# Four of five means from GpSimd sums, the SwiGLU-output norm behind the output projection, score groups and attention work reordered

## The diff under test

GpSimd adds the two chunks of the squares or of the values for the first norm, the SwiGLU-output norm and the layer norm's mean and variance; TensorE then takes each of these means from the one summed chunk. The norm of x1 keeps its two-chunk mean. The SwiGLU-output norm's product moves from the score groups to the place behind the output projection, with its result in bank 7 instead of bank 3; ScalarE's squares and high parts for it come behind the exponentials, and VectorE's low parts and Newton steps behind the residual. The up product now also waits for that norm's factor. The first V product moves from between the attention groups to the place behind the norm of x1. Scores 12 to 15 come directly behind the second attention group, the first down product one step earlier, and the Q and K projections have the layer norm's mean between them. On VectorE the first norm comes ahead of the second residual, and the relu behind the numerators. The last rounds (drain) keep the two-chunk means. Cut to its core:

```diff
+                    pool.tensor_tensor(h1[:, 0, :], h1[:, 0, :], h1[:, 1, :], ALU.add).then_inc(n1_sum.sem, 1)
+
+                def sum_g(b):
+                    pool.wait_ge(n3_act.sem, n3_act.at(b, 1))
+                    pool.tensor_tensor(sq3[:, 0, :], sq3[:, 0, :], sq3[:, 1, :], ALU.add).then_inc(n3_sum.sem, 1)
+
+                def sum_x(b):
+                    pool.wait_ge(x4_dve.sem, x4_dve.at(b))
+                    pool.tensor_tensor(adapt_h[:], x3[:, 0, :], x3[:, 1, :], ALU.add).then_inc(n4_sum.sem, 1)
+
+                def sum_square_x(b):
+                    pool.wait_ge(n4_act.sem, n4_act.at(b, 1))
+                    pool.tensor_tensor(sq4[:, 0, :], sq4[:, 0, :], sq4[:, 1, :], ALU.add).then_inc(n4_sum.sem, 1)
+
                 def low_part(n):
                     _, hi, lo = raw[n]
                     pool.wait_ge(w_hi.sem, n + 1)
+                            if nxt and c == 2:
+                                sum_a(nxt)
                             if starts(f) and c in (1, 3):
+                        sum_x(g)
+                    if f:
+                        sum_g(f)
+                    if g:
+                        sum_square_x(g)
                         layer_out(g)
 
                 def adapter_weights(b):
+                def mean_of_sum(at, total):
+                    return pe.matmul(at, mean_w[:], total, start=True, stop=True)
+
+                def norm_a(b, summed=False):
                     pe.wait_ge(n1_act.sem, n1_act.at(b, 1))
-                    mean(bank[4][:, 0:T], h1).then_inc(n1_pe.sem, 1)
-
-                def project_qk(b):
+                    if summed:
+                        pe.wait_ge(n1_sum.sem, n1_sum.at(b, back=2))
+                        mean_of_sum(bank[4][:, 0:T], h1[:, 0, :]).then_inc(n1_pe.sem, 1)
+                    else:
+                        mean(bank[4][:, 0:T], h1).then_inc(n1_pe.sem, 1)
+                def project_qk(b, only=(0, 1)):
                     pe.wait_ge(n1_dve.sem, n1_dve.at(b))
...
                     for x, done in ((0, q_mm), (1, k_mm)):
+                        if x not in only:
+                            continue
...
+                def norm_g(b, g=None):
+
+                    if starts(b):
+                        pe.wait_ge(hyper_ev.sem, by_act(NHY - 1) + 1)
+                    if g:
+                        pe.wait_ge(n4_dve.sem, n4_dve.at(g, 2))
+                    pe.wait_ge(n3_sum.sem, n3_sum.at(b))
+                    for t in range(TT):
+                        mm = pe.matmul(bank[7][:, t:t + 1], sq3[:, 0, t * P:(t + 1) * P], mean_w[:, 0:1], start=True, stop=True)
+                    mm.then_inc(n3_pe.sem, 1)
...
                     if n == 0:
                         if starts(b):
                             pe.wait_ge(w_lo.sem, 20)
                         pe.wait_ge(n3_lo.sem, n3_lo.at(b))
+                        if not last:
+                            pe.wait_ge(n3_dve.sem, n3_dve.at(b))
                         if b.follows():
                             pe.wait_ge(n4_dve.sem, n4_dve.at(b, 2, back=1))
...
                 def mlp_down(b, t):
                     pe.wait_ge(u_dve.sem, u_dve.at(b))
-                    pe.wait_ge(qT_dve.sem, qT_dve.at(b))
+                    pe.wait_ge(qT_dve.sem, qT_dve.at(b, t + 1))
                 def ln_mean(b):
-                    pe.wait_ge(x4_dve.sem, x4_dve.at(b))
-                    mean(bank[7][:, 0:T], x3).then_inc(n4_pe.sem, 1)
+                    pe.wait_ge(n4_sum.sem, n4_sum.at(b, 1))
+                    mean_of_sum(bank[7][:, 0:T], adapt_h[:]).then_inc(n4_pe.sem, 1)
 
                 def ln_var(b):
-                    pe.wait_ge(n4_act.sem, n4_act.at(b, 1))
-                    mean(bank[6][:, 0:T], sq4).then_inc(n4_pe.sem, 1)
+                    pe.wait_ge(n4_sum.sem, n4_sum.at(b, 2))
+                    mean_of_sum(bank[6][:, 0:T], sq4[:, 0, :]).then_inc(n4_pe.sem, 1)
...
                         if nxt and c == FC:
                             if f:
                                 pe.wait_ge(g_dve.sem, g_dve.at(f, 7))
-                            norm_a(nxt)
+                            norm_a(nxt, summed=f is not None)
+                        if g and c == FC + 1:
+                            mlp_down(g, 0)
...
                             hyper_product(8 + RUN1.index(c))
-                    if g:
-                        mlp_down(g, 0)
                     if a:
                         for h in range(0, 3):
                             scores(a, h)
@@ -803,43 +857,45 @@
                     if a:
                         for h in range(3, 5):
                             scores(a, h)
-                    if f:
-                        norm_g(f)
                     for t in range(4):
                         if a:
-                            if t == 2 and f:
-                                pe.wait_ge(n3_dve.sem, n3_dve.at(f))
                             if t == 0:
                                 for h in range(5, 8):
                                     scores(a, h, nxt)
-                            elif t == 3 and nxt:
-                                project_v(nxt, 0)
+                            if t == 2 and f:
+                                pe.wait_ge(x2_dve.sem, x2_dve.at(f))
                             attend(a, t)
+                            if t == 1:
+                                for h in range(12, 16):
+                                    scores(a, h)
                         if starts(a):
                             hyper_product(4 + t)
                         if starts(f) and t >= 2:
                             hyper_product(12 + t)
                         if g and t < 3:
                             (y_turn, adapter_down, adapter_up)[t](g)
-                        if a and t < 2:
-                            for h in range(4 * t + 8, 4 * t + 12):
+                        if a and t == 0:
+                            for h in range(8, 12):
                                 scores(a, h)
 
                     if nxt:
-                        project_qk(nxt)
+                        project_qk(nxt, (0,))
                     if g:
                         ln_mean(g)
+                    if nxt:
+                        project_qk(nxt, (1,))
                     if a:
                         if starts(a):
                             pe.wait_ge(wo_in.sem, 16)
                         project(a)
+                    if f:
+                        norm_g(f, g)
                     if g:
                         ln_var(g)
-                    if nxt and not a:
-                        project_v(nxt, 0)
                     if a:
                         norm_f(a)
                     if nxt:
+                        project_v(nxt, 0)
                         project_v(nxt, 1)
                     if f:
                         for n in range(8):
...
                     for c in range(FC + 1):
+                        if a and c == FC:
+                            max_row_out(a)
+                        if f and c >= 1:
+                            act_high(f, c - 1)
                         if f and c < FC:
                             silu(f, c)
                         if nxt and c == 1:
                             square_a(nxt)
                         if f and c == 2:
                             bias_x1(f)
-                        if a and c == FC:
-                            max_row_out(a)
-                        if f and c >= 1:
-                            act_high(f, c - 1)
...
                                 if h == H - 1:
                                     den_guess(a, 0)
                                 exps(a, h)
-                            if f and h == 1:
-                                square_g(f)
-                            if f and h == 5:
-                                guess_g(f)
-                            if f and h in (7, 11):
-                                hi_g(f, (h - 7) // 4)
...
                     if f:
-                        keep_x2(f)
+                        square_g(f)
+                        for c in range(DC):
+                            hi_g(f, c)
                     if a:
                         den_guess(a, 1)
                     if nxt:
@@ -1179,6 +1231,8 @@
                         square_x(g)
                     if a:
                         square_f(a)
+                    if f:
+                        guess_g(f)
                     if g:
                         guess_x(g)
                     if a:
@@ -1193,6 +1247,8 @@
                             gelu(f, n)
                         if nxt and n == 1:
                             copy_v(nxt)
+                        if f and n == 3:
+                            keep_x2(f)
                         if a and n == 2:
                             hi_f(a)
 
...
                     dve.tensor_tensor(h1[:], x_in[:], wide(bank[4][:, 0:T]), ALU.mult).then_inc(n1_dve.sem, 1)
+
```

(79 more changed lines are left out.)

## The program it belongs to

```python
x = x + alpha_a * attention(gamma_a * rms(x) + beta_a)        # 16 heads of 16
h = gamma_f * rms(x) + beta_f
x = x + alpha_f * ((silu(h @ gate.T) * (h @ hidden.T)) @ out.T + out_b)
h = x * (scale * rsqrt(mean(x * x, -1) + eps))
val, gate = split(h @ up_w.T)
x = act_quant(val * gelu(gate)) @ ternary(down_w).T + x
x = x + relu(x @ (Wd + dWd).T + bd) @ (Wu + dWu).T + bu       # dWd, dWu from the condition
x = ((x - mean(x)) * rsqrt(var(x) + eps) * weight + bias + tanh(...)) * weight + bias
```

## The kernel as it stood

| | us |
|---|---|
| median of 3 runs (1051.34 to 1051.81) | 1051.48 |
| the profiled execution | 1048.74 |
| its span in the trace | 1046.9 |
| TensorE busy, matmuls | 979.8 (94%) |
| TensorE busy, weight loads | 801.0 (77%) |
| VectorE busy | 751.2 (72%) |
| ScalarE busy | 554.0 (53%) |
| GpSimd busy | 192.0 (18%) |

### Profiler output for the unedited kernel

The page is one execution under the profiler, slowest core; times in us unless marked ns, Lnnn a source line. Parts: engine busy times, 40 slices in busy tenths (PEclk is TensorE's granted clock), DMA queues, the critical chain, the costliest instruction groups (busy, mean ns, idle before and its releaser), DMA issues.

```text
span 1046.9 us, 20910 instructions
## 1 busy us (share of the span) xinstructions
PE 979.8 (94%) x6674; PEld 801.0 (77%) x6674; DVE 751.2 (72%) x1720; ACT 554.0 (53%) x1166; POOL 192.0 (18%) x246
## 2 busy tenths in 40 slices
PE   5585989999999999999999999999999999998995
PEld 4243758888797978888897979788887979786783
DVE  3736467777787878787777778787777878786646
ACT  2163364655546474656555473746555464736442
POOL 1411331112020201111020201121120202011220
PEclk9577999999999999999999999999999999999998
DMA  8994533040302213040403112040404022130000
GB/s 273 280 366 146 202 147 107 2 143 2 120 22 83 59 41 101 1 141 1 141 1 109 33 60 81 21 121 1 141 1 130 12 82 60 41 92 2 21 21 11
DMA packets 78320, 89.43 MB, mean 85 GB/s; under 512 B 18688, under 2 KB 64912, under 8 KB 75664
## 3 DMA queue, kind: packets, MB, share of 16 engines
q1 hardware_dynamic: 72640, 63.86, 20.5%
q0 software_dynamic: 2304, 16.78, 4.3%
q10 hardware_dynamic: 3344, 8.39, 2.3%
HBM read 63.14 MB, written 25.31 MB: 84 GB/s over the span
## 4 chain that ended last, share of the span: by engine, by line
PE 72%; issue 10%; DVE 8%; DMA 5%; ACT 2%; SPq 2%; POOL 1%; DVEq 0%; ACTq 0%; POOLq 0%
PE bank L652 15%; PE bank L696 12%; PE bank L666 8%; PE bank L611 6%; PE bank L621 6%; PE bank L593 5%; PE bank L567 5%; PE bank L553 3%; PE bank L713 2%; PE bank L576 2%; PE bank L676 1%; PE bank L733 1%; PE bank L727 1%; DVE probs L1297 1%; DMA par_a<-cond_dram 1%
## 5 line engine op out<-in xcount | busy, mean ns | idle before, releaser
L1306 DVE TENSOR_REDUCE neg_max<-bank 128x2 f32<-128x512 f32 x256 | 162.1, 684 | 0.9 <-PE bank L593 0.9
L495 POOL TENSOR_TENSOR act_lo<-act_f,act_hi 128x256 fp32r<-128x256 f32 x120 | 89.4, 750 | 392.6 <-ACT act_hi L1048 392.6
L1005 ACT ACTIVATE probs<-bank 128x512 f32<-128x512 f32 x256 | 139.7, 598 | 25.7 <-PE bank L611 21.0
L1042 ACT ACTIVATE silu_g<-bank 128x256 f32<-128x256 f32 x128 | 49.2, 385 | 193.3 <-PE bank L652 193.2
L1084 ACT ACTIVATE gelu_g<-bank,r 128x256 f32<-128x256 f32 x128 | 60.9, 476 | 93.7 <-PE bank L696 92.0
L652 PE MATMUL bank<-h_hi,gh_hi 128*128 128x256 f32 x512 | 103.9, 285 | 4.6 <-DVE h_lo L1369 4.6
L652 PE MATMUL bank<-h_lo,gh_hi 128*128 128x256 f32 x512 | 103.5, 284 | 0.0
L652 PE MATMUL bank<-h_hi,gh_lo 128*128 128x256 f32 x512 | 103.3, 283 | 0.0
L1375 DVE TENSOR_TENSOR act_f<-bank,silu_g 128x256 f32<-128x256 f32 x128 | 53.8, 421 | 63.4 <-ACT silu_g L1042 63.4
L593 PE MATMUL bank<-k_stack,q_stack 128*128 128x512 f32 x256 | 87.8, 430 | 7.8 <-DMA k_stack<-k_dram 6.5
L652 PEld LDWEIGHTS bank<-h_hi,gh_hi 128*128 128x128 f32 x512 | 83.3, 190 | 13.1 <-issue 8.3
(11 more groups left out here) (190 smaller groups left out, 2048.2 us busy)
## 6 DMA issues: line engine op xcount, KB each, us to landing
hyper<-w_hyper POOLq DMA_DIRECT2D x16, 1024.0 KB, 7.4
q_stack<-q_dram SPq DMA_DIRECT2D x96, 128.0 KB
k_stack<-k_dram SPq DMA_DIRECT2D x96, 128.0 KB
q_dram<-probs SPq DMA_DIRECT2D x16, 512.0 KB, 2.8
k_dram<-probs SPq DMA_DIRECT2D x16, 512.0 KB, 3.6
x_res<-xT SPq DMA_DIRECT2D x16, 256.0 KB, 2.8
x_in<-xT SPq DMA_DIRECT2D x15, 256.0 KB, 2.8
out<-xc SPq DMA_DIRECT2D x15, 256.0 KB, 2.5
```

The lines of the kernel that those rows point to most:

```text
L495: pool.tensor_tensor(act_lo[:, c % 3, :], act_f[:, c % 2, :], act_hi[:, c % 3, :].bitcast(F32), ALU.subtract).then_inc(g_lo.sem, 1)
L1005: act.activation(probs[:, h % SLOTS], halves(SCORE_BANKS[h]), ACT.Exp, scale=float(H / D) ** 0.5).then_inc(s_exp.sem, 1)
L1306: dve.tensor_reduce(neg_max[:, qt, :, pair:pair + 1].rearrange("p a o -> p (a o)"), halves(n % 3), AX_X, ALU.max, negate=True).then_inc(ma ...
```

## Forecast, written ahead of the run

The prediction took TensorE to bound the kernel mid-run: 1051.5 us, less 25 us for halved matmuls of four means, plus 3 us of exposed waits, gives 1029 us, range 1020 to 1050.

## On the chip

Faster: a run takes 2.4% less time than it did.

The changed kernel took 1025.7 us, the median of 4 runs (1025.16 to 1026.13), against 1051.64 us before: a ratio of 0.9756, 95% interval 0.9737 to 0.9775. The forecast was 1029 us. The profiled execution took 1025.16 us, with a span of 1023.4 us and a mean granted clock of 0.962 of full speed.

What follows compares the result with a forecast made beforehand.

Steps and rivals of the forecast that it cites:

- What leaves TensorE's queue should leave the time: Mid-run, TensorE bounds the kernel, waiting 1.7 us from 500 to 900 us; removed work shortens the time unless a new wait replaces it.
- The removed work: On TensorE, four means lose half of their matmuls, about 0.9 us each: 1.8 us per batch, 25 us over fourteen batches.
- The allowance for waits: Layer norm's variance: GpSimd's sum falls between the squares and a TensorE product; 0.2 us exposed wait per batch, 3 us.
- ScalarE's work had to leave the softmax loop: Softmax loop: squares and high parts leave it, letting exponentials keep up with a TensorE that lost filler; no size given.
- The way to end slower: Both layer-norm hops open, 2 x 0.75 us, and K's low part late: 2.1 against 1.8 us per batch, 1056 us; slower 0.14.

## Afterwards

### Why the prediction came near the time, and the step that failed

The prediction said 1029 us: 25 us of matmuls removed, 3 us of new waits, and nothing for the reorder itself. The kernel took 1025.7 us. The total came near because errors in its terms offset each other, and that is luck: the short means with their sums are worth about 18 us in the new order, not 22, and the reorder is worth about 8.

The main cause is that two parts work together. The new order alone, with two-chunk means, took 0.9925 of the time before (0.0075 x 1051.6, about 8 us less). The short means alone, in the old order and with the second chunk left out so that nothing passes through GpSimd, took 0.9917 (8.7 us less); with GpSimd's sums in the old order 1.0033, so nothing was gained. Both together took 0.9756 (0.0244 x 1051.6, about 26 us less), 9 us more than the two add up to. The new order fills TensorE's idle time in the projection stage (projections, norms, first up products), and puts work of TensorE over every hop through GpSimd, that is, over the time between the squares or values and GpSimd's sum of them.

- **"What leaves TensorE's queue should leave the time" failed as a step.** It rested on TensorE's matmuls waiting for only 1.7 us between 500 and 900 us. In the old order, with short means and no hop through GpSimd, the time fell by 8.7 us, not by 25. A batch fell by 0.83 us (58.18 to 57.35), while TensorE's busy time in it fell by 1.44 us (57.89 to 56.45). The score stage (scores and attention) stayed at 15.78 us, because TensorE now waited for the SwiGLU's last low part (GpSimd's subtraction of the rounded high part), and in the projection stage its idle time grew from 0.29 to 0.66 us, nearly all of it for the squares of x1, the sum behind the attention. TensorE was full, but in those two stages chains through the other engines ran just behind it. In the new order most of what left the queue left the time, 1.32 of 1.74 us per batch.
- **The removed work was sized right.** The prediction counted 1.8 us per batch; in the new order the four means are 0.43 + 0.43 + 0.45 + 0.43 = 1.74 us shorter with one chunk than with two.
- **The allowance for waits stood at the wrong place and was too small.** It was 0.2 us per batch, 3 us, for the sum of the layer norm's variance. That sum costs nothing that shows: with the second chunk left out and no sums at all, the changed kernel took 1025.18 us against 1025.7 us. But 0.42 us per batch (1.74 less 1.32), about 6 us, came back as waits elsewhere: 0.25 us at the first score groups, where the profile names no releaser, and 0.19 us at the output projection, where the weight loads now wait up to 0.3 us for VectorE's attention output.
- **The reorder was priced at nothing.** It was taken as what lets the rest happen; alone it is worth about 8 us.
- **ScalarE's work had to leave the softmax loop**, as the prediction said, without a price. With the squares and high parts back among the exponentials, the kernel took 1041.96 us, 16 us of the 26; a wait of ScalarE for x2, the sum behind the SwiGLU, 0.70 us in the batch read, is in that.
- **The way to end slower did not come.** It had both hops of the layer norm open, and K's low part late. In the new order neither shows mid-run. In the old order with the sums TensorE waited 0.48 us for the variance's sum, but that stage was as long without the sums (13.31 and 13.32 us). The hop with a price there was one that the prediction did not name: TensorE waited 0.75 us for the sum of the SwiGLU-output norm, and the score stage became 0.77 us longer.

How the profile could have told: the 1.7 us were the waits of the matmuls' rows alone. Rows of matmuls carry modelled ends, and short waits can vanish in them; the rows of weight loads show the same waits longer. Three of the waits of the weight loads before, from 500 to 900 us (total us, times, longest), at the up product (L696), the norm of x1 (L638) and the SwiGLU's output product (L666):

```profile
PEld bank L696 <- DVE act_u L1413: 7.6, 28, 0.5
PEld bank L638 <- ACT h L958: 4.5, 7, 0.6
...
PEld bank L666 <- POOL act_lo L495: 1.4, 7, 0.2
```

The last two are the waits that grew when the means were cut short in the old order, here from 500 to 800 us: for the squares of x1 from 0.6 to 1.0 us at most, for the SwiGLU's low part from 0.2 to 0.6 us.

```profile
PEld bank L644 <- ACT h L977: 6.1, 6, 1.0
PEld bank L672 <- POOL act_lo L495: 3.2, 5, 0.6
```

The Trainium skill, "Perfetto Trace Analysis", section "Tensor Engine Instruction (MATMUL, LD_WEIGHTS)", says that a matmul's end is estimated and not observed. No row here can show the true end; what the rows show is that the wait for the squares of x1 in the kernel before reads 0.2 us at most on the matmuls and 0.6 us on the weight loads. A weight load's wait can in turn hold time in which earlier matmuls still ran: where the low part held TensorE in the old order with short means, the weight loads wait 0.64 us and the matmuls 0.23 us. So the longer figure is an upper bound and not the loss itself.

What stays open: the order has several moves (score groups 12 to 15, the V product, the norm product, the down product ahead of the SwiGLU's last output product, the relu, the SwiGLU's high part ahead of its silu on ScalarE). Only ScalarE's norm work was moved back alone; the share of the others was not tried.

### What to carry to other kernels

Before you cut work from an engine that looks full, look at what ends right behind it in that stage: a chain that ends a few tenths of a microsecond later takes the cut back. Hand part of a reduction to an idle engine only where the busy one has other work to run over the hop; short means by way of the same 0.73 us sums gave nothing in one order and about 18 us in the other. Price a reorder by the idle time that it fills, stage by stage.

### What the runs showed of the hardware

In the new order GpSimd's 57 additional instructions ran beside VectorE without a cost that shows: VectorE was busy for 751.2 us before and after, with the same 1720 instructions, while GpSimd went from 192.0 to 231.9 us. In the old order one of the sums did slow VectorE. The two instructions that scale the first norm took 1.05 us while GpSimd summed the SwiGLU-output norm's squares, and 0.73 us in the same order without the sums:

```profile
550.09 0.73 POOL L488 TENSOR_TENSOR sq<-sq 128x256 f32<-128x256 f32 x1 [2.75 <-ACT sq L1003]
550.24 1.05 DVE L1336 TENSOR_SCALAR h<-h,par_a 128x256 f32<-128x256 f32 x2
```

```profile
541.87 0.73 DVE L1310 TENSOR_SCALAR h<-h,par_a 128x256 f32<-128x256 f32 x2
```

The Trainium skill, "GPSIMD Engine Reference", section "Specifications", names the SBUF interfaces as shared with VectorE, with contention for those of its instructions that run in a 2-port mode or read two SBUF inputs. That such contention exists agrees with the 1.05 us against 0.73 us; which of the two conditions holds there, no run here shows.

The SwiGLU-output norm's product, four matmuls with one column each, took 0.34 us in the chain of waits right behind the output projection of the changed kernel, and 0.55 us among the score groups of the old order, for the same instructions. With eight matmuls it was 0.79 and 0.99 us. Why the place makes 0.2 us is not shown:

```profile
549.07 0.34 PE bank L729 x4
```

```profile
541.76 0.55 PE bank L696 x4
```
